# The second weight loaded and signed behind the first, its absolute sum on VectorE, and the first steps of three engines reordered

## The chip, the core and the metric

One core of one Trainium2 chip runs the whole program: TensorE (PE), VectorE (DVE), ScalarE (ACT), GpSimd (POOL) and SyncE (SP), each with its own stream of instructions, tied together by semaphores. The metric is the device time of one execution in microseconds (us).

## The reference

Two layers over 1024 tokens (32 x 32) of width 256. Layer 0 is a feed-forward network with ternary weights and 8-bit rounding; layer 1 is a mixture of 16 experts, 2 per token, with 2 shared experts. Only layer 0 is touched by the change:

```python
def _L0_cond_ref(x, subjects, weights, bias):
    w = weights[subjects]; b = bias[subjects]
    return jnp.einsum('bct,bcd->bdt', x, w) + b[:, :, None]

def simple_rms_norm(x, dim):
    rms = jnp.sqrt(jnp.mean(x * x, axis=-1, keepdims=True) + EPS_RMS)
    return x / rms * dim ** (-0.5)
def activation_quant(x):
    scale = 127.0 / jnp.clip(jnp.max(jnp.abs(x), axis=-1, keepdims=True), EPS_Q)
    return jnp.clip(jnp.round(x * scale), -128, 127) / scale
def weight_quant(w):
    return jnp.sign(w) * jnp.mean(jnp.abs(w))
def bit_linear(x, w, b, dim_in):
    return jnp.einsum('bsd,od->bso', activation_quant(simple_rms_norm(x, dim_in)), weight_quant(w)) + b

h = bit_linear(x, w1, b1, 256)       # w1: 1024 x 256
h = jax.nn.gelu(h, approximate=False)
h = bit_linear(h, w2, b2, 1024)      # w2: 256 x 1024
...
x = x + _L0_ffn_ref(_L0_cond_ref(x, ...), ...)
x = x + _L1_ffn_ref(_L1_cond_ref(x, ...), ...)
```

## The kernel before

The 1024 rows are 8 tiles of 128 (`NT`). Every engine's program is written out by hand, so the order of the code is the order on the engine. SyncE and ScalarE also issue the DMAs, each on a queue of its own.

Front (layer 0), per tile g. Two setups for all tiles: for each weight the sum of absolute values per partition goes into `wabs`, TensorE's `mean(n)` adds it over the partitions with a matrix of ones (semaphore `t_mean`), and VectorE's `mean` copies it to `wmean`; ScalarE's Sign makes the bf16 weights `w1s`, `w2s`. The weights land side by side in `raw`: w1 from ScalarE's queue (line 440), w2 from SyncE's (line 266), which stands there behind 16 small DMAs `blk<-table`, the conditions' matrices of tiles 2 to 5, and b1's.

- `condition0(p)` on TensorE: f32 products for tiles 2p and 2p+1 (blk x x_sb into S); `rows0(p)` on ScalarE copies them out as h0 (line 448) and squares them with an accumulated sum (line 451).
- `scaled0(p)` on VectorE: maxima of both tiles (line 606), the scale (612, 613) and the variance (626). `quantised0(g)` on GpSimd (340) rounds h0; `inverse_root` (329) is its power of -0.5.
- `turn0(g)` on TensorE transposes the rounded tile (854); `taken0(g)` on VectorE makes bf16 `qT` of it (639); `up0(g)` on TensorE is the product with w1s, 4 matmuls of 512 columns into M[0].
- `pre1(g)` on VectorE scales that and adds b1 (686); every second one is led by `factor` (632). ScalarE: Gelu (491) and sum of squares (493). VectorE: maximum (707) and scale. GpSimd: `quantised1(g)` (345). TensorE: `turn1(g)` (934), 8 transposes. ScalarE: `quantised(g)` copies them out as qT (475). TensorE: `down0(g)` with w2s. VectorE: `rows1(g)` (694).
- Then per tile `condition1`, `rows_out` (469), `turny` (944), `out_turned` (479), `logits`, which lead into layer 1.

The main loop of all engines runs over `i in STEPS` (0 to 7) with fixed lags: step i has pre1(i+1), taken0(i+2) and the maximum of tile i on VectorE; Gelu(i) and quantised(i-1) on ScalarE; down0(i-2), up0(i+2), turn1(i-1) on TensorE; quantised0(i+3) and quantised1(i) on GpSimd. `FRONT_H0 = {0: 2, 1: 3}` puts rows0(2) and rows0(3) into steps 0 and 1 on ScalarE, and `FRONT_SCALE = {0: 2, 2: 3}` puts scaled0(2) and scaled0(3) into steps 0 and 2 on VectorE; tiles 4 and 5 belong to p = 2.

The absolute sum of w2 is on ScalarE in step 0, in two halves, after Gelu(0) and ahead of rows0(2):

```python
                if i == 0:
                    act.wait_ge(d_w2, 16)
                    for k in range(2):
                        nc.scalar.activation(junk[:, :], raw[:, (2 + k) * F1:(3 + k) * F1], ACT.Abs, accum_out=wabs[:, 1 + k:2 + k]).then_inc(a_abs, 1)
```

Behind the front come the choice of experts (to about 84 us), 31 steps of expert products (84 to 131 us) and the combination (to the end). Their code is not touched.

Of the kernel before, what the change touches and what calls it, by code (L numbers as in the profile page):

```python
# [5 lines left out]
P = 128  # L6
# [38 lines left out]
def adaln_moe(nc, x, idx, idxrow, table0, tab0, table1, w1t, b1, w2t, b2, wa, wshared, bshared, wfirst, wlast, bdown, out):  # L45
# [4 lines left out]
    with ctx:  # L50
# [39 lines left out]
        wabs = sb("wabs", [P, 3])  # L90
# [94 lines left out]
        def group(names):  # L185
# [15 lines left out]
        a_sign, a_abs, a_h0, a_sq0, a_gelu, a_sq1, a_q1, a_y, a_yT, a_aff, a_shg, a_gl, a_xrT, a_scaled, a_ends, a_sig, a_comb = group(  # L201
            "a_sign a_abs a_h0 a_sq0 a_gelu a_sq1 a_q1 a_y a_yT a_aff a_shg a_gl a_xrT a_scaled a_ends a_sig a_comb")
# [45 lines left out]
        def _(sp):  # L248
# [17 lines left out]
            sp.dma_start(w2_sb, w2t.rearrange("(k p) o -> p k o", p=P)).then_inc(d_w2, 16)  # L266
# [32 lines left out]
        def _(pool):  # L299
# [137 lines left out]
        def _(act):  # L437
            act.dma_start(tab0_sb[:, :, :], tab0).then_inc(d_tab, 16)
            act.dma_start(x_sb[:, 0:HALF, :], x[0:HALF * P].rearrange("(g p) d -> p g d", p=P)).then_inc(d_x[0], 16)
            act.dma_start(w1_sb, w1t.rearrange("(k p) o -> p k o", p=P)).then_inc(d_w1, 16)  # L440
            act.dma_start(x_sb[:, HALF:NT, :], x[HALF * P:].rearrange("(g p) d -> p g d", p=P)).then_inc(d_x[1], 16)
# [23 lines left out]
            nc.scalar.activation(w1s[:, :, :], w1_sb, ACT.Sign).then_inc(a_sign, 1)  # L465
            rows0(1)
# [20 lines left out]
            for i in STEPS:  # L487
# [77 lines left out]
        def _(dve):  # L565
# [133 lines left out]
            for i in STEPS:  # L699
# [10 lines left out]
                if i % 2:  # L710
                    variance(1, i // 2, F1)
# [448 lines left out]
```

## Time and profile before

| | us |
|---|---|
| median of 3 runs | 157.35 |
| the 3 runs | 157.89, 155.54, 157.35 |
| the profiled execution | 154.59 |
| its span | 152.9 |
| VectorE / ScalarE / TensorE / GpSimd busy | 92.3 / 73.0 / 121.2 / 76.1 |

The profile is one execution. Its span runs from the first instruction to the last. The timeline gives for each group of instructions its start and duration, the engine, the line of the kernel and the tiles (written <- read), and in brackets how long the engine had been idle and what released it. `PEld` is TensorE's loading of weights. The clock column is the share of full TensorE clock that was granted.

### The profile page before, as it was taken

What the parts mean: (1) busy time and instruction counts of PE and PEld (TensorE: products, weight loads), DVE (VectorE), ACT (ScalarE), POOL (GpSimd) and SP (SyncE); (2) the same over time, 40 slices, a digit from 0 to 9 for tenths busy, and PEclk for the clock granted to TensorE, in tenths of its full rate; (3) what the DMA queues carried; (4) which work ended last, traced back from release to release, by engine and by line L of the source; (5) the groups of instructions that cost most, each with busy time, mean ns of one, the idle gap of its engine ahead of it and who ended that gap; (6) DMA issues with size and microseconds to landing.
All of it is one profiled execution on the core that took longest, in us unless ns stands there. A gap on an engine that the chain in (4) does not pass through costs nothing.

```text
span 152.9 us, 2895 instructions
## 1 busy us (share of the span) xinstructions
PE 121.2 (79%) x767; PEld 96.5 (63%) x767; DVE 92.3 (60%) x237; ACT 73.0 (48%) x147; POOL 76.1 (50%) x119
## 2 busy tenths in 40 slices
PE   0528628675998799899998999999599999999900
PEld 0206314553665678667886999999499999755500
DVE  2783738789889656738682156755366566522293
ACT  1382599599597996318112544544122222202400
POOL 7640124667685759506065766550027677710830
PEclk9999996999999999999999999999999999999995
DMA  4983600001994012100088389886738883228625
GB/s 141 374 254 74 217 7 8 7 12 21 302 377 180 0 36 71 47 22 0 4 246 307 88 277 276 241 271 179 192 91 277 271 270 111 90 73 303 246 94 180
DMA packets 15980, 23.83 MB, mean 156 GB/s; under 512 B 4811, under 2 KB 9181, under 8 KB 15837
## 3 DMA queue, kind: packets, MB, share of 16 engines
q1 hardware_dynamic: 12237, 16.04, 34.5%
q0 software_dynamic: 1536, 4.20, 8.0%
q10 hardware_dynamic: 2192, 3.41, 6.2%
q8 instruction: 7, 0.11, 0.3%
q14 instruction: 8, 0.07, 0.1%
HBM read 19.44 MB, written 4.19 MB: 155 GB/s over the span
## 4 chain that ended last, share of the span: by engine, by line
PE 58%; DVE 13%; issue 13%; ACT 7%; DMA 5%; POOL 2%; DVEq 0%; ACTq 0%
PE M L827 25%; PE S L827 16%; PE T L827 11%; DMA stage<-y_rows,token 4%; ACT stage L491 3%; DVE stats L707 2%; PE T L1040 2%; PE M L934 2%; DVE x_sb L812 2%; DVE stats L632 2%; DVE wabs L617 1%; DMA idx_sb<-idx 1%; DVE qT L639 1%; ACT qT L475 1%; ACT yT_sb L479 1%
## 5 line engine op out<-in xcount | busy, mean ns | idle before, releaser
L827 PEld LDWEIGHTS M<-raw,wnow 128*128 128x128 f32 x248 | 32.2, 191 | 3.7 <-issue 2.3
L827 PE MATMUL M<-raw,wnow 128*128 x248 | 32.9, 276 | 1.7 <-issue 1.7
L427 POOL DMA_INDIRECT token_out<-rr,dest x16 | 15.4, 965 | 17.5 <-DVE rr L781 16.3
L541 ACT ACTIVATE stage<-M,wnow 128x128 f32<-128x128 f32 x31 | 11.4, 368 | 24.4 <-PE M L827 23.2
L773 DVE SCALAR_TENSOR_TENSOR stage<-M,wnow,stage 128x128 f32<-128x128 f32 x31 | 10.9, 350 | 17.7 <-ACT stage L541 16.6
L420 POOL DMA_INDIRECT stage<-y_rows,token x16 | 15.5, 971 | 12.1 <-PE T L1040 6.0
L827 PE MATMUL S<-x_sb,blk 128*128 128x256 f32 x32 | 12.7, 508 | 8.9 <-DVE blk L586 5.6
L827 PE MATMUL S<-wdown,stage 128*128 x62 | 18.4, 380 | 0.0
L781 DVE SCALAR_TENSOR_TENSOR rr<-S,mask,rr 128x256 f32 x31 | 15.0, 483 | 4.1 <-PE S L827 3.3
L827 PEld LDWEIGHTS S<-x_sb,blk 128*128 128x128 f32 x32 | 6.5, 239 | 11.6 <-issue 7.7
L345 POOL TENSOR_SCALAR stage<-stage,stats 128x1024 f32<-128x1024 f32 x8 | 9.0, 1122 | 9.4 <-DVE stats L613 9.4
L827 PE MATMUL M<-w1s,qT 128*128 128x512 bf16 x32 | 9.1, 411 | 3.8 <-DVE qT L639 3.1
L707 DVE TENSOR_REDUCE stats<-stage 128x1 f32<-128x1024 f32 x8 | 9.7, 1214 | 3.7 <-ACT stage L491 3.7
L686 DVE SCALAR_TENSOR_TENSOR stage<-M,stats,b_sb 128x1024 f32<-128x1024 f32 x8 | 10.3, 1282 | 1.5 <-PE M L827 0.9
L475 ACT ACTIVATE qT<-M 128x1024 bf16<-128x1024 f32 x8 | 8.2, 1022 | 5.9 <-PE M L934 5.8
L827 PE MATMUL S<-w2s,qT 128*128 128x256 bf16 x64 | 8.3, 273 | 1.6 <-ACT qT L475 1.6
L827 PEld LDWEIGHTS S<-wdown,stage 128*128 128x128 f32 x62 | 9.5, 192 | 0.1
L491 ACT ACTIVATE stage<-stage 128x1024 f32<-128x1024 f32 x8 | 8.5, 1058 | 1.5 <-DVE stage L686 1.5
L759 DVE TENSOR_TENSOR x_sb<-x_sb,T 128x256 f32<-128x256 f32 x8 | 3.4, 421 | 9.5 <-PE T L827 9.5
L827 PE MATMUL T<-wsh,stage 128*128 128x256 f32 x32 | 8.9, 402 | 0.0
L340 POOL TENSOR_SCALAR rq<-h,stats 128x256 f32<-128x256 f32 x8 | 3.8, 484 | 10.0 <-DVE stats L613 10.0
L534 ACT ACTIVATE raw<-T 128x256 f32<-128x256 f32 x16 | 6.1, 384 | 5.5 <-PE T L1040 5.5
(163 smaller groups left out, 230.9 us busy)
## 6 DMA issues: line engine op xcount, KB each, us to landing
wnow<-wfirst SPq DMA_DIRECT2D x31, 257.0 KB, 3.7
wdown<-wlast SPq DMA_DIRECT2D x1, 2048.0 KB, 9.8
x_sb<-x ACTq DMA_DIRECT2D x2, 512.0 KB, 5.6
raw<-w1t ACTq DMA_DIRECT2D x1, 1024.0 KB, 6.6
raw<-w2t SPq DMA_DIRECT2D x1, 1024.0 KB, 5.4
y_rows<-y_sb SPq DMA_DIRECT2D x8, 128.0 KB, 1.8
wdown<-token_out SPq DMA_DIRECT2D x4, 256.0 KB, 5.0
wdown<-token_out ACTq DMA_DIRECT2D x4, 256.0 KB, 5.3
```

What stands on the lines that cost most here:

```text
L345: nc.gpsimd.tensor_scalar(hid[:, g % HIDS, :], hid[:, g % HIDS, :], st[1][:, SCALE, g:g + 1], MAGIC, ALU.mult, ALU.add).then_inc(p_rq1, 1)
L420: nc.gpsimd.indirect_dma_start(xr[:, w % RING, :], None, y_rows, bass.IndirectOffsetOnAxis(ap=token[:, w:w + 1], axis=0)).then_inc(d_xr[w ...
L427: nc.gpsimd.indirect_dma_start(token_out, bass.IndirectOffsetOnAxis(ap=dest[:, w:w + 1], axis=0), rr[:, w, :], None).then_inc(d_sent, 16)
L475: nc.scalar.activation(qT1[:, g % QBUF, :, :], Q, ACT.Copy, bias=-MAGIC).then_inc(a_q1, 1)
L491: nc.scalar.activation(hid[:, i % HIDS, :], pre[:, i % 2, :], ACT.Gelu).then_inc(a_gelu, 1)
L534: nc.scalar.activation(xrT[:, w, :, :], T_f(w % 2, KD), ACT.Copy).then_inc(a_xrT, 1)
L541: nc.scalar.activation(gl[:, t % 2, :], M[1 - t % 2][:, 0:P], ACT.Gelu, bias=wnow[:, t % AHEAD, GB:GB + 1]).then_inc(a_gl, 1)
L686: nc.vector.scalar_tensor_tensor(pre[:, g % 2, :], M[0][:, :], st[0][:, DEQ, g:g + 1], b1_sb[:, :], ALU.mult, ALU.add).then_inc(v_pre, 1)
L707: nc.vector.tensor_reduce(st[1][:, AMAX, i:i + 1], hid[:, i % HIDS, :], AX.X, ALU.max, apply_absolute_value=True).then_inc(v_max1, 1)
L773: nc.vector.scalar_tensor_tensor(gT[:, t % 3, :], M[1 - t % 2][:, 512:512 + P], wnow[:, t % AHEAD, UB:UB + 1], gl[:, t % 2, :], ALU.add, A ...
L781: nc.vector.scalar_tensor_tensor(here, S[t % 2][:, 0:D], mask[:, t:t + 1], here, ALU.mult, ALU.add).then_inc(v_acc, 1)
L827: return nc.tensor.matmul(o, l, r, start=start, stop=stop)
```

## The change

Five edits, all in the front:

- w2's DMA is issued on ScalarE's queue right behind w1's, ahead of the second half of x and of b2, and no longer on SyncE's.
- ScalarE signs w2 right behind w1, ahead of rows0(1). Its two Abs passes are gone; VectorE sums w2 with one reduction, in front of the main loop. `wabs` has two columns, and TensorE's `mean(1)` is one matmul.
- TensorE: mean(0) between turn0(0) and turn0(1); up0(0) ahead of condition0(1) and up0(1) ahead of condition0(2); in the loop turn1(i-1) ahead of up0(i+2), and mean(1) ahead of turn0(4).
- VectorE: mean(0) between taken0(0) and taken0(1); scaled0(2) and scaled0(3) behind the maximum of their step; mean(1) ahead of rows1.
- GpSimd: in steps 0 and 2 the inverse root of layer 0 behind quantised1. The counts that the engines wait for (`VARS`, `POWS`) follow.

```diff
@@ sync
             blocks(0, blk0, table0, N0 - 1, 4, d_blk0)
-            sp.dma_start(w2_sb, w2t.rearrange("(k p) o -> p k o", p=P)).then_inc(d_w2, 16)
             blocks(0, blk0, table0, N0 - 1, 6, d_blk0)
@@ gpsimd
             for i in STEPS:
-                if i in FRONT_SCALE:
-                    inverse_root(0, FRONT_SCALE[i])
                 if 4 <= i + 3 < NT:
                     quantised0(i + 3)
                 quantised1(i)
                 if i % 2:
                     inverse_root(1, i // 2)
+                if i in FRONT_SCALE:
+                    inverse_root(0, FRONT_SCALE[i])
@@ scalar
             act.dma_start(w1_sb, w1t.rearrange("(k p) o -> p k o", p=P)).then_inc(d_w1, 16)
+            act.dma_start(w2_sb, w2t.rearrange("(k p) o -> p k o", p=P)).then_inc(d_w2, 16)
             act.dma_start(x_sb[:, HALF:NT, :], x[HALF * P:].rearrange("(g p) d -> p g d", p=P)).then_inc(d_x[1], 16)
@@
             nc.scalar.activation(w1s[:, :, :], w1_sb, ACT.Sign).then_inc(a_sign, 1)
+            act.wait_ge(d_w2, 16)
+            nc.scalar.activation(w2s[:, :, :], w2_sb, ACT.Sign).then_inc(a_sign, 1)
             rows0(1)
@@
-                if i == 1:
-                    act.wait_ge(d_w2, 16)
-                    nc.scalar.activation(w2s[:, :, :], w2_sb, ACT.Sign).then_inc(a_sign, 1)
-                if i == 0:
-                    act.wait_ge(d_w2, 16)
-                    for k in range(2):
-                        nc.scalar.activation(junk[:, :], raw[:, (2 + k) * F1:(3 + k) * F1], ACT.Abs, accum_out=wabs[:, 1 + k:2 + k]).then_inc(a_abs, 1)
-                        act.wait_ge(a_abs, k + 1)
@@ vector
-            def weight_sum():
-                dve.wait_ge(d_w1, 16)
-                nc.vector.tensor_reduce(wabs[:, 0:1], w1_sb.rearrange("p k o -> p (k o)"), AX.X, ALU.add, apply_absolute_value=True).then_inc(v_abs, 1)
+            def weight_sum(n):
+                dve.wait_ge((d_w1, d_w2)[n], 16)
+                nc.vector.tensor_reduce(wabs[:, n:n + 1], (w1_sb, w2_sb)[n].rearrange("p k o -> p (k o)"), AX.X, ALU.add,
+                                        apply_absolute_value=True).then_inc(v_abs, 1)
@@
-            weight_sum()
+            weight_sum(0)
             taken0(0)
+            mean(0, D)
             taken0(1)
-            mean(0, D)
+            weight_sum(1)
@@
                 if i + 2 < NT:
                     taken0(i + 2)
-                if i in FRONT_SCALE:
-                    scaled0(FRONT_SCALE[i])
                 dve.wait_ge(a_gelu, i + 1)
...
                 if i % 2:
                     variance(1, i // 2, F1)
+                if i in FRONT_SCALE:
+                    scaled0(FRONT_SCALE[i])
+                if i == 1:
+                    mean(1, F1)
                 if i >= 2:
                     rows1(i - 2)
-                if i == 1:
-                    mean(1, F1)
@@ tensor
             turn0(0)
+            mean(0)
             turn0(1)
-            condition0(1)
-            mean(0)
             pe.wait_ge(a_sign, 1)
             up0(0)
+            condition0(1)
+            up0(1)
             condition0(2)
-            up0(1)
             turn0(2)
@@
                 if i >= 2:
                     down0(i - 2)
+                if i >= 1:
+                    turn1(i - 1)
                 if i + 2 < NT:
                     up0(i + 2)
-                if i >= 1:
-                    turn1(i - 1)
+                if i == 1:
+                    mean(1)
...
                 if 4 <= i + 3 < NT:
                     turn0(i + 3)
-                if i == 1:
-                    mean(1)
```

The first place is TensorE, from the first transposes to the first steps of the main loop. `T<-ident_f,rq` are the transposes turn0 (854), `T<-wabs,ones_f` is a mean, `S<-x_sb,blk` is condition0, `M<-w1s,qT` is up0 and `M<-ident_f,stage` is turn1 (934). Before:

```order
L854 MATMUL T<-ident_f,rq 128x128 x4
L827 MATMUL S<-x_sb,blk 128x256 x2
L827 MATMUL T<-wabs,ones_f 128x1
L827 MATMUL M<-w1s,qT 128x512 x4
L827 MATMUL S<-x_sb,blk 128x256 x2
L827 MATMUL M<-w1s,qT 128x512 x4
L854 MATMUL T<-ident_f,rq 128x128 x4
L827 MATMUL S<-x_sb,blk 128x256 x2
L827 MATMUL M<-w1s,qT 128x512 x8
L934 MATMUL M<-ident_f,stage 128x128 x8
L854 MATMUL T<-ident_f,rq 128x128 x2
L827 MATMUL T<-wabs,ones_f 128x1 x2
```

In the changed kernel (823 is what was line 827, 844 was 854, 925 was 934):

```order
L844 MATMUL T<-ident_f,rq 128x128 x2
L823 MATMUL T<-wabs,ones_f 128x1
L844 MATMUL T<-ident_f,rq 128x128 x2
L823 MATMUL M<-w1s,qT 128x512 x4
L823 MATMUL S<-x_sb,blk 128x256 x2
L823 MATMUL M<-w1s,qT 128x512 x4
L823 MATMUL S<-x_sb,blk 128x256 x2
L844 MATMUL T<-ident_f,rq 128x128 x4
L823 MATMUL S<-x_sb,blk 128x256 x2
L823 MATMUL M<-w1s,qT 128x512 x4
L925 MATMUL M<-ident_f,stage 128x128 x8
L823 MATMUL M<-w1s,qT 128x512 x4
```

The mean moved between the first two turn0, each of the first two up0 moved ahead of one condition0, and the eight transposes of turn1 moved between up0(2) and up0(3), which stood side by side.

The second place is VectorE behind scaled0(0), up to the maxima of tiles 2 and 3. `wabs<-raw` is a weight's sum, `qT<-T` is taken0, `wmean<-T` is mean, `stage<-M,stats,b_sb` is pre1 and `stats<-h` are the maxima in scaled0. Before:

```order
L617 TENSOR_REDUCE wabs<-raw 128x1
L639 TENSOR_SCALAR qT<-T 128x256 x2
L621 TENSOR_SCALAR wmean<-T 128x1
L632 SCALAR_TENSOR_TENSOR stats<-stats,wmean 128x2
L686 SCALAR_TENSOR_TENSOR stage<-M,stats,b_sb 128x1024
L606 TENSOR_REDUCE stats<-h 128x1 x2
```

In the changed kernel (611 was 617, 634 was 639, 616 was 621, 627 was 632, 682 was 686, 600 was 606):

```order
L611 TENSOR_REDUCE wabs<-raw 128x1
L634 TENSOR_SCALAR qT<-T 128x256
L616 TENSOR_SCALAR wmean<-T 128x1
L634 TENSOR_SCALAR qT<-T 128x256
L611 TENSOR_REDUCE wabs<-raw 128x1
L627 SCALAR_TENSOR_TENSOR stats<-stats,wmean 128x2
L682 SCALAR_TENSOR_TENSOR stage<-M,stats,b_sb 128x1024
L600 TENSOR_REDUCE stats<-h 128x1 x2
```

The sum of the second weight came in ahead of the first pre1, and the mean moved ahead of the second taken0.

The third place is VectorE from pre1(1) to the first instructions of step 1. `stats<-stage` is the maximum of a hidden tile (707). Before:

```order
L686 SCALAR_TENSOR_TENSOR stage<-M,stats,b_sb 128x1024
L639 TENSOR_SCALAR qT<-T 128x256
L606 TENSOR_REDUCE stats<-h 128x1 x2
L612 TENSOR_SCALAR stats<-stats 128x2
L613 RECIPROCAL stats<-stats 128x2
L626 TENSOR_SCALAR stats<-stats 128x2
L707 TENSOR_REDUCE stats<-stage 128x1
L612 TENSOR_SCALAR stats<-stats 128x1
L613 RECIPROCAL stats<-stats 128x1
L632 SCALAR_TENSOR_TENSOR stats<-stats,wmean 128x2
L686 SCALAR_TENSOR_TENSOR stage<-M,stats,b_sb 128x1024
```

In the changed kernel (701 was 707, 606 was 612, 607 was 613, 621 was 626):

```order
L682 SCALAR_TENSOR_TENSOR stage<-M,stats,b_sb 128x1024
L634 TENSOR_SCALAR qT<-T 128x256
L701 TENSOR_REDUCE stats<-stage 128x1
L606 TENSOR_SCALAR stats<-stats 128x1
L607 RECIPROCAL stats<-stats 128x1
L600 TENSOR_REDUCE stats<-h 128x1 x2
L606 TENSOR_SCALAR stats<-stats 128x2
L607 RECIPROCAL stats<-stats 128x2
L621 TENSOR_SCALAR stats<-stats 128x2
L627 SCALAR_TENSOR_TENSOR stats<-stats,wmean 128x2
L682 SCALAR_TENSOR_TENSOR stage<-M,stats,b_sb 128x1024
```

The maximum of hidden tile 0 and its scale moved ahead of scaled0(2), the two maxima over h0 with their three followers.

## Rows read from the trace of the kernel before

**Rows 1.** the page's head: span and instructions

```profile
span 152.9 us, 2895 instructions
```

**Rows 2.** windows by stage: busy time (instructions) of each engine, granted clock, DMA

```profile
core 0: us, PE busy (x) PEld busy (x) DVE busy (x) ACT busy (x) POOL busy (x), PEclk, DMA share, GB/s
...
16.10:51.20 35.10, 25.30 (x154) 16.93 (x153) 27.96 (x61) 28.59 (x48) 20.66 (x28) 0.95 0.36 114
```

**Rows 3.** timeline, VectorE's waits: start, us, engine, line, operation, [idle before, releaser]

```profile
16.13 1.28 DVE L686 SCALAR_TENSOR_TENSOR stage<-M,stats,b_sb 128x1024 f32<-128x1024 f32 x1 [0.88 <-PE M L827]
...
22.65 0.78 DVE L606 TENSOR_REDUCE stats<-h 128x1 f32<-128x256 f32 x2 [2.41 <-ACT h L448]
...
24.03 1.21 DVE L707 TENSOR_REDUCE stats<-stage 128x1 f32<-128x1024 f32 x1
...
26.21 1.28 DVE L686 SCALAR_TENSOR_TENSOR stage<-M,stats,b_sb 128x1024 f32<-128x1024 f32 x1 [0.46 <-DVE stats L632]
...
30.39 0.16 DVE L621 TENSOR_SCALAR wmean<-T 128x1 f32<-128x1 f32 x1 [0.99 <-PE T L827]
...
33.64 1.22 DVE L707 TENSOR_REDUCE stats<-stage 128x1 f32<-128x1024 f32 x1 [0.33 <-ACT stage L491]
...
42.40 1.22 DVE L707 TENSOR_REDUCE stats<-stage 128x1 f32<-128x1024 f32 x1 [0.80 <-ACT stage L491]
...
51.15 1.22 DVE L707 TENSOR_REDUCE stats<-stage 128x1 f32<-128x1024 f32 x1 [1.13 <-ACT stage L491]
```

**Rows 4.** timeline, ScalarE around the wait of 2.41 us

```profile
19.78 1.06 ACT L503 ACTIVATE stage<-raw 128x1024 bf16<-128x1024 f32 x1
...
22.14 0.84 ACT L448 ACTIVATE h<-S,side 128x256 f32<-128x256 f32 x2
...
26.22 1.91 ACT L499 ACTIVATE w2s<-raw 128x2048 bf16<-128x2048 f32 x1
```

**Rows 5.** timeline, one turn of the later loop: VectorE, TensorE, TensorE's reader

```profile
37.70 0.41 DVE L639 TENSOR_SCALAR qT<-T 128x256 bf16<-128x256 f32 x1
...
38.17 1.04 PE L827 MATMUL M<-w1s,qT 128*128 128x512 bf16 x4 [0.66 <-DVE qT L639]
...
40.12 1.02 ACT L475 ACTIVATE qT<-M 128x1024 bf16<-128x1024 f32 x1 [1.74 <-PE M L934]
```

**Rows 6.** timeline, VectorE in the first 15 us

```profile
9.46 2.27 DVE L617 TENSOR_REDUCE wabs<-raw 128x1 f32<-128x2048 f32 x1
...
12.91 0.42 DVE L639 TENSOR_SCALAR qT<-T 128x256 bf16<-128x256 f32 x1 [0.84 <-PE T L854]
...
14.84 0.16 DVE L621 TENSOR_SCALAR wmean<-T 128x1 f32<-128x1 f32 x1 [1.50 <-PE T L827]
```

**Rows 7.** timeline and DMA issues: the two weights' transfers

```profile
1.72 0.53 ACTq L440 DMA_DIRECT2D raw<-w1t  x1
...
raw<-w1t ACTq DMA_DIRECT2D x1, 1024.0 KB, 6.6
raw<-w2t SPq DMA_DIRECT2D x1, 1024.0 KB, 5.4
```

**Rows 8.** windows of the first 12 us, columns as in rows 2

```profile
5.00:8.00 3.00, 2.29 (x4) 1.00 (x4) 2.28 (x8) 0.56 (x2) 1.63 (x12) 1.00 1.01 378
8.00:12.00 4.00, 0.66 (x2) 0.29 (x2) 3.40 (x6) 3.21 (x6) 1.63 (x3) 1.00 0.71 211
```

**Rows 9.** timeline, GpSimd: quantising one tile's hidden rows

```profile
35.34 1.12 POOL L345 TENSOR_SCALAR stage<-stage,stats 128x1024 f32<-128x1024 f32 x1 [0.78 <-DVE stats L613]
```

**Rows 10.** timeline and windows, TensorE's f32 products at both levels of the clock

```profile
15.86 1.03 PE L827 MATMUL S<-x_sb,blk 128*128 128x256 f32 x4
...
22.72 2.04 PE L827 MATMUL S<-x_sb,blk 128*128 128x256 f32 x4 [1.92 <-issue]
...
24.55 1.56 PE L827 MATMUL M<-w1s,qT 128*128 128x512 bf16 x4
...
22.50:25.50 3.00, 2.78 (x7) 1.72 (x8) 2.60 (x8) 2.90 (x8) 0.69 (x1) 0.50 0.05 7
```

More of the change, by code:

```diff
@@ L89, in adaln_moe @@
         w2s = sb("w2s", [P, KF, D], bf16)
-        wabs = sb("wabs", [P, 3])
+        wabs = sb("wabs", [P, 2])
         wmean = sb("wmean", [P, 2])
@@ L200, in adaln_moe @@
         v_res = sems("v_res", NT)
-        a_sign, a_abs, a_h0, a_sq0, a_gelu, a_sq1, a_q1, a_y, a_yT, a_aff, a_shg, a_gl, a_xrT, a_scaled, a_ends, a_sig, a_comb = group(
-            "a_sign a_abs a_h0 a_sq0 a_gelu a_sq1 a_q1 a_y a_yT a_aff a_shg a_gl a_xrT a_scaled a_ends a_sig a_comb")
+        a_sign, a_h0, a_sq0, a_gelu, a_sq1, a_q1, a_y, a_yT, a_aff, a_shg, a_gl, a_xrT, a_scaled, a_ends, a_sig, a_comb = group(
+            "a_sign a_h0 a_sq0 a_gelu a_sq1 a_q1 a_y a_yT a_aff a_shg a_gl a_xrT a_scaled a_ends a_sig a_comb")
         t_mean, t_c0, t_turn0, t_turn1, t_turny, t_mm1, t_mm2, t_c1, t_logit, t_count, t_place, t_ends, t_named, t_pairs = group(
@@ L221, in adaln_moe @@
         for i in STEPS:
+            if i % 2:
+                VARS[1, i // 2] = len(VARS) + 1
             if i in FRONT_SCALE:
                 VARS[0, FRONT_SCALE[i]] = len(VARS) + 1
+        for i in STEPS:
             if i % 2:
-                VARS[1, i // 2] = len(VARS) + 1
-        for i in STEPS:
+                POWS[1, i // 2] = len(POWS) + 1
             if i in FRONT_SCALE:
                 POWS[0, FRONT_SCALE[i]] = len(POWS) + 1
-            if i % 2:
-                POWS[1, i // 2] = len(POWS) + 1
         def logit_bank(q):
@@ L829, in mean @@
             def mean(n):
-                if n == 0:
-                    pe.wait_ge(v_abs, 1)
-                    mm(T[1][:, 0:1], ones_f[:, :], wabs[:, 0:1]).then_inc(t_mean, 1)
-                else:
-                    pe.wait_ge(a_abs, 2)
-                    for k in range(2):
-                        last = mm(T[1][:, 256:257], ones_f[:, :], wabs[:, 1 + k:2 + k], k == 0, k == 1)
-                    last.then_inc(t_mean, 1)
+                pe.wait_ge(v_abs, n + 1)
+                mm(T[1][:, n * 256:n * 256 + 1], ones_f[:, :], wabs[:, n:n + 1]).then_inc(t_mean, 1)
             def condition0(p):
```

## The prediction

> **What bounds the kernel now.** I read the page first, then the windows by stage, then the timeline of the front, engine by engine. The profiled execution spans 152.9 us [rows 1] and took 154.59 us in all, so 1.7 us lie around the span. Its total is below the median of the runs shown (157.35 us), inside the same scatter of about 2 us. I make the sum on the profiled execution and subtract it from the median.
>
> The change touches the front only: the first feed-forward network, about 0 to 58 us. From VectorE's first pre-activation (line 686, call it pre1(0)) at 16.13 us to its maximum for tile 6 (line 707) at 51.15 us are 35.0 us. The window over that stretch shows VectorE busy for 27.96, ScalarE for 28.59, TensorE for 25.30 and GpSimd for 20.66 us [rows 2]. Nobody is full, but two engines are near it. So the question is which waits of VectorE sit on the chain. Six of them are in rows 3: 2.41, 0.46, 0.99, 0.33, 0.80 and 1.13, together 6.12 us. With the 27.96 busy that is 34.1 of the 35.0; the last 0.9 are gaps between instructions that depend on each other.
>
> The largest, 2.41 us at 22.65, waits for h0 of tiles 4 and 5 [rows 3]. ScalarE makes them only at 22.14, because its two absolute sums over the second weight stand ahead from 19.78 on [rows 4]. Behind the waiting instruction on VectorE stands the maximum of hidden tile 0, at 24.03 [rows 3], though its Gelu came out before ScalarE began those sums. The next two (0.46 and 0.99) follow from it: TensorE got tiles 4 and 5 late and the second weight's mean later still, and ScalarE spent another 1.91 us at 26.22 on the second sign [rows 4].
>
> The last three waits are of another kind. In the later turns TensorE does up0 before turn1, and up0 has to wait for VectorE's qT. Rows 5 show it: qT is taken at 37.70, up0 runs at 38.17 for 1.04 us, then come the transposes of the hidden rows, and ScalarE, idle for 1.74 us, starts their copy at 40.12. GpSimd had finished those hidden rows at 36.46 (35.34 plus 1.12, rows 9).
>
> **The change, part by part.**
>
> The second sum goes from ScalarE to VectorE. Removed from ScalarE: two passes of 1.06 us, the first in rows 4, each with its accumulator read; from 19.78 to the start of h0 at 22.14 they fill 2.36 us. Added on VectorE: one reduction over the same number of elements as the first weight's, 2.27 us [rows 6]. It stands ahead of pre1(0). What hides it is idle time that VectorE has there now: 0.84 ahead of 12.91, 1.50 ahead of 14.84 [rows 6] and 0.88 ahead of 16.13 [rows 3], in all 3.22 us. Walked in the new order: the first sum ends at 11.73. TensorE's mean comes right behind turn0(0) and I give it 0.9 us, so its copy on VectorE is at 12.6 to 12.8; turn0(1) follows, and the second qT is taken from 13.2 to 13.6. The second sum then runs from 13.6 to 15.9, the 0.2 us factor to 16.1, and pre1(0) starts at 16.15 against 16.13 before. Cost of this edit at the front: nothing. Without that cover it would be 2.27.
>
> The second weight's transfer moves from SyncE's queue to ScalarE's, behind w1 and ahead of the second half of x and b2. It must land by 13.6, when VectorE wants it. w1 is issued at 1.72 and lands 6.6 us later, at 8.3 [rows 7]. From 5 to 8 us the DMA engines move 378 GB/s [rows 8]. The lower bound is therefore 8.3 + 1.05 MB / 378 GB/s = 11.1. The upper bound: from 8 to 12 us they move 211 GB/s for 4 us, 0.84 MB, which is all that was left; with 1.05 MB more and everything finishing together, it is 8 + 1.89/0.378 = 13.0. Both are ahead of 13.6, so I take no wait. x's second half and b2 land by 13.0 too, and are first wanted by condition0(2) at about 18.6 and later. The bias b1, on SyncE's queue, is wanted at 15.9. On SyncE one issue less brings the blocks of the later tiles a little sooner, and nobody waits for them. On ScalarE the extra issue, 0.53 us like w1's [rows 7], comes while the engine is all but idle: 0.56 us busy from 5 to 8 us [rows 8].
>
> The Trainium skill ("DMA: Bandwidth & Descriptors", Queues, rings and completion order) says each DMA engine takes turns, packet by packet, between the queues that have work. By it b1 on SyncE's queue would share with w2 on ScalarE's and w2 would land near my upper bound, 0.6 us before it is wanted; by strict order it would be near the lower. The sum is the same by either.
>
> The second sign moves ahead of rows0(1) on ScalarE: 1.91 us [rows 4]. ScalarE is idle there, since rows0(1) waits for TensorE. The first sign ends at 11.3, w2 is there at 11.1 to 13.0, so the second ends by 14.9. TensorE goes from turn0(1), done at 13.2, through up0(0) at half clock, 1.56 [rows 10], to condition0(1), whose first tile then comes at about 15.8. Rows0(1) ends at about 18, so the first Gelu moves from right behind pre1(0) (16.13 + 1.28, 17.4) to 18.1. VectorE wants it at 20.6: hidden.
>
> The orders. With scaled0(2) behind the maximum of tile 0, VectorE's walk is: pre1(0) to 17.4; up0(1) behind it to 18.5 (1.04, rows 5); pre1(1) 18.6 to 19.9, as before; then qT of tile 2. Its transposes now stand behind condition0(2), 1.03 us at full clock [rows 10], so VectorE waits 0.3 us where it waited 2.41, and takes it at 20.2 to 20.6. The maximum of tile 0 starts at 20.6 (24.03 before), scaled0(2) follows to 23.7, and up0(2) is done at 23.4 behind condition0(3), so pre1(2) starts at 23.9 (26.21 before): 2.3 us gained, and the 0.46 is gone. The mean leaves 0.2 of the 0.99. Then turn1 ahead of up0: hidden rows of a tile are transposed as soon as GpSimd has them, its 1.12 us [rows 9] after VectorE's scale, and in each turn of my walk that is about 1 us before the qT for which up0 waits. So up0 loses nothing and ScalarE gets its copy some 2 us sooner. The waits of 0.33 and 0.80 go. Of the 1.13 some 0.7 stay, as ScalarE is then the one that is full. GpSimd's swapped inverse root is 0.7 us ahead of the maximum's user or behind it; it had 14 us idle here, I take nothing. For small hand-overs that my walk meets on the way I leave 0.5.
>
> Sum: 6.12 minus what stays (0.3 + 0.2 + 0.7 + 0.5 = 1.7) is 4.4 us. Behind 51 us the order of all engines is as before, and everything there hangs on this chain, so the gain is kept. 154.59 becomes 150.2, and the median 157.35 becomes 153.0. The forecast's own range is a gain of 3.0 (another 1.4 of the waits stays) to 5.6 (the 0.7 and the 0.5 go too): 151.8 to 154.4.
>
> **The rivals.**
>
> *The later turns keep their pace.* Each turn is a ring over four engines, and ScalarE with its 28.59 us busy is as full as VectorE. If turn1 first only moves its waiting elsewhere, the 0.33, the 0.80 and the 1.13 stay and the gain is 4.4 minus 1.5, or 2.9: 154.5. For it: both engines are near full. Against it: ScalarE's own 1.74 us of idleness in rows 5 hangs on up0 alone.
>
> *TensorE falls to half clock in the front.* From 22.5 to 25.5 the granted clock is 0.50, the lower of 1.2 and 2.4 GHz [rows 10], after an engine that had been mostly idle. There two condition products take 2.04 us instead of 1.03, and up0 1.56 [rows 10] instead of 1.04 [rows 5]. In the new order the same stretch is busier, and I count it at full clock. If the clock falls all the same, up0(2) ends 1.5 us later, pre1(2) 1.1 later, and the gain is 3.3: 154.1. The Trainium skill ("TensorE: Matmul & The Clock Gate", HAM oscillation) warns that short bursts of matmuls between waits make the clock fall again and again.
>
> *Slower: the second weight comes late.* VectorE's reduction waits for w2 with the whole chain behind it, and ScalarE's sign with rows0(1) behind it. Each microsecond past 13.6 is one lost. The gain is used up at 13.6 + 4.4 = 18.0, about where w2 lands today from its late issue; a landing at 20 gives 2 us slower, 159.4. For it: w2 takes 5.4 us [rows 7] even with little beside it. Against it: both bounds above are 5 us away from that point.
>
> *Nothing comes out of it*, 157.35: a later stage takes the gain back. I see no row for it, since the stages behind are chained through the data.
>
> **How the numbers follow.** Chances: forecast 0.58, later turns keep their pace 0.18, half clock 0.12, late weight 0.06, nothing 0.06. About 2% (3.1 us) is what a measurement of this kernel can tell from no change, so faster means below 154.2. The forecast's case lies there nine times in ten and the half-clock case about half: 0.60 faster. The pace case, the nothing case, and the remainders of the others make 0.33 within 2%. The late weight counts as slower, with a little for its milder forms: 0.07. The range reaches from 151.0 (a gain of the forecast's upper end, with the runs' scatter) to 156.2, which takes in half clock and pace with their scatter, and leaves out the late weight, nothing, and a little of the tails.
>
> **What would show it.** In the changed profile: w2's landing before 13.6 and no idle time ahead of the second reduction; pre1(0) at 16.1 to 16.2; the maximum of tile 0 at about 20.6; pre1(2) near 23.9 with the granted clock still 1.00; ScalarE's copy of the hidden rows right behind its other work with no 1.7 us of idleness; the maximum of tile 6 at about 46.7. The prediction is wrong if pre1(0) comes a microsecond late, if VectorE's idle time from there to tile 6 is still above 3.5 us, or if these rows are early and the end is not.

## The result, and the profile after

| | before | changed |
|---|---|---|
| median, us | 156.81 (4 runs) | 152.45 (4 runs) |
| lowest to highest | 155.54 to 157.89 | 149.30 to 155.76 |
| the profiled execution, its span | 154.59, 152.9 | 151.16, 149.4 |

The ratio is 0.965, with a 95% interval of 0.9581 to 0.972: faster by 3.5%, against the 2.8% that were forecast. (The ratio leaves out two executions of the changed kernel, at 153.75 and 155.76 us, whose mean granted clock was 0.93; the median has them in.) Measured a second time, beside later experiments, its four runs took 148.86, 149.57, 152.77 and 155.43 us against a median of 156.52 for the kernel before: 3.4% at the medians.

The head of the page and the clock line of the changed kernel. Each digit of the clock line is the granted TensorE clock in a fortieth of the span:

```profile
span 149.4 us, 2886 instructions
...
PEclk9999999996999999599999999999999999999955
```

The windows by stage, cut at VectorE's maximum of tile 6; the columns are those of [rows 2]:

```profile
16.10:46.80 30.70, 24.88 (x153) 17.98 (x155) 28.44 (x61) 26.59 (x48) 20.32 (x27) 0.94 0.29 87
46.80:80.00 33.20, 31.12 (x200) 25.10 (x197) 19.52 (x70) 15.38 (x31) 16.11 (x24) 0.95 0.32 109
```

VectorE is busy for 28.44 of the 30.7 us there; before it was 27.96 of 35.1 [rows 2]. The timeline of VectorE in front of the loop (line 611 is a weight's sum, 616 the mean, 634 qT, 682 pre1):

```profile
9.46 2.27 DVE L611 TENSOR_REDUCE wabs<-raw 128x1 f32<-128x2048 f32 x1
...
12.41 0.16 DVE L616 TENSOR_SCALAR wmean<-T 128x1 f32<-128x1 f32 x1 [0.35 <-PE T L823]
13.01 0.42 DVE L634 TENSOR_SCALAR qT<-T 128x256 bf16<-128x256 f32 x1 [0.44 <-PE T L844]
13.35 2.27 DVE L611 TENSOR_REDUCE wabs<-raw 128x1 f32<-128x2048 f32 x1
...
15.79 1.28 DVE L682 SCALAR_TENSOR_TENSOR stage<-M,stats,b_sb 128x1024 f32<-128x1024 f32 x1
```

The DMA issues of the front, with size and us from issue to landing, and ScalarE's first rows from the timeline (ACTq is its own issuing):

```profile
raw<-w1t ACTq DMA_DIRECT2D x1, 1024.0 KB, 5.8
raw<-w2t ACTq DMA_DIRECT2D x1, 1024.0 KB, 8.4
...
b_sb<-b SPq DMA_DIRECT2D x1, 512.0 KB, 6.2
```

```profile
2.28 0.49 ACTq L440 DMA_DIRECT2D raw<-w2t  x1
...
3.73 1.86 ACTq L442 DMA_DIRECT2D b_sb<-b  x1
5.61 1.28 ACT L462 ACT_TABLE_LOAD   x1 [5.61 <-issue]
6.91 0.20 ACT L462 ACTIVATE warm<-ones_f 128x1 f32<-128x1 f32 x1
```

The second sum starts at 13.35 with no idle time ahead of it, and pre1(0) at 15.79, 0.34 us ahead of before [rows 3]. From there to the maximum of tile 6 (701 is the maximum of a hidden tile; the rows below are the maximum of tile 0, pre1(2), pre1(5) and the maximum of tile 6):

```profile
19.82 1.21 DVE L701 TENSOR_REDUCE stats<-stage 128x1 f32<-128x1024 f32 x1
...
23.08 1.28 DVE L682 SCALAR_TENSOR_TENSOR stage<-M,stats,b_sb 128x1024 f32<-128x1024 f32 x1
```

```profile
36.72 1.28 DVE L682 SCALAR_TENSOR_TENSOR stage<-M,stats,b_sb 128x1024 f32<-128x1024 f32 x1 [1.34 <-PE M L823]
...
45.92 1.22 DVE L701 TENSOR_REDUCE stats<-stage 128x1 f32<-128x1024 f32 x1
```

Of the six waits of rows 3, together 6.12 us, none is left, and one new one is there: 1.34 us ahead of 36.72. The maximum of tile 6 starts at 45.92 instead of 51.15, 5.2 us earlier. Two stretches of TensorE at half clock stand in the windows (TensorE alone; the third number from the end is the granted clock, so 0.66 is about 3.4 of the 5 us at half clock):

```profile
32.00:37.00 5.00, 5.00 (x27) 0.66 0.06 11
...
60.00:64.00 4.00, 4.00 (x25) 0.57 0.00 1
```

The first makes the 1.34. TensorE's timeline there shows the eight transposes of turn1 in 1.91 us (1.04 at full clock) and up0 behind them, for which pre1(5) at 36.72 waits:

```profile
33.16 1.91 PE L925 MATMUL M<-ident_f,stage 128*128 128x128 f32 x8
34.87 1.81 PE L823 MATMUL M<-w1s,qT 128*128 128x512 bf16 x4
```

The second lies in the choice of experts and costs 1.5 us: the first transposes of the expert stage start at 80.41 instead of 84.14, only 3.7 us earlier, and in another execution of the changed kernel, which has no such stretch there (r2_after_again, below), at 78.91. The end is 3.5 earlier. Before, changed, and changed in that other execution:

```profile
84.14 0.41 PE L1040 MATMUL T<-ident_f,stage 128*128 128x128 f32 x2 [0.79 <-DMA stage<-y_rows,token]
80.41 0.41 PE L1031 MATMUL T<-ident_f,stage 128*128 128x128 f32 x2 [0.79 <-DVE stage L654]
78.91 0.41 PE L1031 MATMUL T<-ident_f,stage 128*128 128x128 f32 x2 [0.79 <-DVE stage L654]
```

### The profile page after: what moved, and what is told of

Same layout as the page of the kernel before. It is cut to its first block, busy times and chain, and to the rows that moved or that the text cites. A ratio compares the mean times of both kernels' runs of the same rounds, so it can differ in the third digit from the quotient of the medians.

```text
span 149.4 us, 2886 instructions
## 1 busy us (share of the span) xinstructions
PE 122.4 (82%) x763; PEld 98.1 (66%) x765; DVE 94.5 (63%) x238; ACT 70.4 (47%) x143; POOL 76.0 (51%) x119
## 4 chain that ended last, share of the span: by engine, by line
PE 65%; DVE 17%; issue 9%; ACT 4%; POOL 1%; DMA 1%; DVEq 0%; ACTq 0%
PE M L823 28%; PE S L823 18%; PE T L823 13%; DVE stats L701 3%; DVE wabs L611 2%; PE T L1031 2%; PE M L925 2%; DVE x_sb L808 2%; DMA idx_sb<-idx 1%; ACT stage L493 1%; DVE stats L606 1%; PE T L935 1%; DVE stage L682 1%; DVE qT L634 1%; DVE stats L600 1%
## 5 line engine op out<-in xcount | busy, mean ns | idle before, releaser
L419 POOL DMA_INDIRECT stage<-y_rows,token x16 | 15.5, 970 | 12.1 <-PE T L1031 6.0
L823 PE MATMUL S<-x_sb,blk 128*128 128x256 f32 x32 | 11.7, 474 | 8.4 <-DVE blk L580 5.6
L925 PE MATMUL M<-ident_f,stage 128*128 128x128 f32 x64 | 9.3, 292 | 0.7 <-POOL stage L344 0.7
L823 PE MATMUL M<-yT_sb,wsh 128*128 128x256 f32 x32 | 9.2, 435 | 0.0
L925 PEld LDWEIGHTS M<-ident_f,stage 128*128 128x128 f32 x64 | 7.9, 151 | 1.5 <-issue 0.8
```

The source lines that it names most:

```text
L419: nc.gpsimd.indirect_dma_start(xr[:, w % RING, :], None, y_rows, bass.IndirectOffsetOnAxis(ap=token[:, w:w + 1], axis=0)).then_inc(d_xr[w ...
L823: return nc.tensor.matmul(o, l, r, start=start, stop=stop)
L925: last = nc.tensor.transpose(Q[:, k, :], hid[:, g % HIDS, k * P:(k + 1) * P], ident_f[:, :])
```

## Experiments

The reading that tells most is the start of VectorE's maximum of tile 6 (51.15 before, 45.92 changed): it lies ahead of whatever the clock does later. It is read from one profiled execution of each kernel, and stretches at half clock ahead of it move it too. All ratios are to the kernel before, with their 95% intervals.

**The two halves of the change.** The weight's part alone, in the old orders (the DMA behind w1's on ScalarE's queue instead of SyncE's, the sign behind the first sign, the sum on VectorE):

```diff
@@ the kernel before
+            act.dma_start(w2_sb, w2t.rearrange("(k p) o -> p k o", p=P)).then_inc(d_w2, 16)
...
+            nc.scalar.activation(w2s[:, :, :], w2_sb, ACT.Sign).then_inc(a_sign, 1)
...
             taken0(1)
             mean(0, D)
+            weight_sum(1)
```

> The kernel before with the weight's part of the change alone: w2's DMA behind w1's, its sign behind the first, its sum on VectorE behind mean(0); all orders as before. My theory (what counts are VectorE's waits from its first pre-activation to its maximum of tile 6): mean(0) stays behind condition0(1), about 14.8 us, so the sum runs 15.0 to 17.3 and pre1(0) starts near 17.5, 1.4 us later than before; against that ScalarE is rid of its sums and its later sign, so the wait of 2.41 us shrinks under 1. The maximum of tile 6 at 49.5 to 50 us (51.15 before, 45.92 with the change), the whole 1 to 2 us faster than before. The rival, that the weight's part is all of the gain and the orders are decoration, wants tile 6 at 46 to 46.5 and the whole 5 us faster.

```profile
17.48 1.28 DVE L682 SCALAR_TENSOR_TENSOR stage<-M,stats,b_sb 128x1024 f32<-128x1024 f32 x1
```

```profile
28.72 0.16 DVE L616 TENSOR_SCALAR wmean<-T 128x1 f32<-128x1 f32 x1 [0.76 <-PE T L823]
...
32.25 1.22 DVE L703 TENSOR_REDUCE stats<-stage 128x1 f32<-128x1024 f32 x1 [0.60 <-ACT stage L493]
...
41.01 1.22 DVE L703 TENSOR_REDUCE stats<-stage 128x1 f32<-128x1024 f32 x1 [0.79 <-ACT stage L493]
...
49.76 1.22 DVE L703 TENSOR_REDUCE stats<-stage 128x1 f32<-128x1024 f32 x1 [1.13 <-ACT stage L493]
```

Pre1(0) at 17.48, tile 6 at 49.76, ratio 0.9889 (0.9793 to 0.9984). As expected: the 2.41 us are gone, but 1.35 of it went to the later pre1(0), and the waits of the later turns are all there again (0.60, 0.79, 1.13). The rival, that the weight's part is all of the gain, wanted 46 to 46.5 and is out.

The orders alone, with the DMA, the Abs passes and the sign where they were:

> The changed kernel with the weight's part undone: w2's DMA on SyncE's queue, two Abs passes on ScalarE in step 0 and the sign in step 1; all new orders kept. My theory: pre1(0) is about 1 us earlier than before (mean and up0 earlier, no sum ahead of it), the maximum of tile 0 no longer waits for h0 of tiles 4 and 5, but up0(2) still stands behind condition0(3), which stands behind ScalarE's Abs, so pre1(2) comes near 25 to 26; turn1 first gives another 1.5. The maximum of tile 6 at 48 to 49.5 us, the whole 2 to 3 us faster than before. The rival, that the orders are all of the gain, wants it at 46 to 46.5.

```profile
19.23 1.20 DVE L706 TENSOR_REDUCE stats<-stage 128x1 f32<-128x1024 f32 x1
...
22.74 0.78 DVE L606 TENSOR_REDUCE stats<-h 128x1 f32<-128x256 f32 x2 [1.92 <-ACT h L448]
...
26.46 1.28 DVE L687 SCALAR_TENSOR_TENSOR stage<-M,stats,b_sb 128x1024 f32<-128x1024 f32 x1 [2.13 <-issue]
```

Tile 6 at 49.94, ratio 0.9821 (0.9744 to 0.9898). The maximum of tile 0 is early (19.23), and the waits come back behind it, 1.92 for h0 and 2.13 for up0(2). I expected 48 to 49.5; about 7 us at half clock in this execution, around 24 and 38 us, are the likely rest. At tile 6 neither half explains the result: 1.4 and 1.2 us by themselves, 5.2 together. How much of the difference is a true interaction is not shown by these two runs: the halves' clocks differ, and in the whole times they are 1.1% and 1.8% faster, which with their intervals can still add up to the 3.5%.

**Each order undone in the changed kernel.** First up0 ahead of turn1 again, then scaled0 ahead of the maximum:

```diff
@@ e3_up_first, TensorE
-                if i >= 1:
-                    turn1(i - 1)
                 if i + 2 < NT:
                     up0(i + 2)
+                if i >= 1:
+                    turn1(i - 1)
@@ e4_scale_first, VectorE (GpSimd's inverse_root and the counts likewise)
                     taken0(i + 2)
+                if i in FRONT_SCALE:
+                    scaled0(FRONT_SCALE[i])
                 dve.wait_ge(a_gelu, i + 1)
```

> The changed kernel with one order undone: up0(i+2) ahead of turn1(i-1) again in TensorE's loop. My theory: ScalarE's copy of the hidden rows hangs on up0 and so on VectorE's qT again, waits of 0.8 to 1.5 us come back ahead of the copy and of VectorE's later maxima, in all 1.5 us: the maximum of tile 6 at 47.2 to 47.8 us instead of 45.92. The rival, that each turn is limited by VectorE's or ScalarE's own work whatever TensorE does first, wants 45.9 to 46.2.

> The changed kernel with one order undone: scaled0(2) and scaled0(3) ahead of the maximum of their step on VectorE, GpSimd's inverse roots where they were. My theory: with the Abs passes gone from ScalarE, h0 of tiles 4 and 5 is there at about 20.8, VectorE comes at 19.9, so only 0.9 of the 2.41 us comes back, and the maximum of tile 0 is at about 22.2 rather than 19.82, turn1(0) later by the same; the maximum of tile 6 at 46.5 to 47.5 us instead of 45.92. The rival, that this order alone carries the 2.41 us, wants 48 to 48.5.

```profile
51.31 1.22 DVE L701 TENSOR_REDUCE stats<-stage 128x1 f32<-128x1024 f32 x1 [1.12 <-ACT stage L493]
```

Tile 6 at 51.31 and 46.48; ratios 0.9819 (0.9729 to 0.9909) and 0.958 (0.9492 to 0.9668). The second is as expected, a small loss in this reading. The first is far outside: 5.4 us, not 1.5. But its record has TensorE at half clock from 28 to nearly 35 us, the other has none, and in both the slow products of the start last until about 21 us and pre1(1) comes 0.9 us later than in the changed kernel. So order and clock are mixed in both readings.

**The clock.** The changed kernel once more, and then with products that nobody reads where TensorE waits:

> The changed kernel once more, unaltered. Two theories on why its maximum of tile 6 was early by 5.2 us and its expert products by only 3.7: by the first, TensorE's granted clock falls at places that differ from one execution to the next, so this execution's record puts the half-clock stretches elsewhere than at 33 to 36.5 and 60 to 64 us, and the two times move by 1 to 1.5 us with them. By the second the order of the work sets the places, and they come again at the same two, within half a microsecond.

```profile
32.00:37.00 5.00, 5.00 (x27) 0.66 0.06 11
...
60.00:64.00 4.00, 3.77 (x34) 1.00 0.00 1
```

The first stretch is there again to the digit, and tile 6 at 45.90; the second is not there, and the expert stage is 1.5 us earlier. So one theory holds for each: the first place is the same in both executions, the second was there in one of the two. Over the eight executions of this kernel the times run from 148.9 us at a mean clock of 0.986 to 155.8 at 0.934.

```diff
@@ e8_fill, TensorE
+            def fill(n):
+                for k in range(n):
+                    mm(T[1][:, 256:384], ones_f[:, :], ones_f[:, :])
+            fill(14)
             condition0(0)
+            fill(9)
...
             turn0(0)
+            fill(6)
             mean(0)
...
             condition0(1)
+            pe.wait_ge(v_mean, 1)
+            fill(6)
             up0(1)
@@ in the loop: fill(4) ahead of up0(3), fill(10) ahead of condition1(0)
```

> The changed kernel with 49 small products of ones (128 x 128, f32, into a PSUM bank that is free there, read by nobody) where TensorE waits in the front: 14 ahead of condition0(0), 9 behind it, 6 behind turn0(0), 6 ahead of up0(1), 4 ahead of up0(3), 10 ahead of condition1(0). If TensorE's half clock is what costs in the front, they make the first products run at full clock: condition0(0) takes 1.1 instead of 2.3 us, and since ScalarE waits for it, everything comes 0.5 to 1 us sooner; no half-clock stretch between 16 and 50 us; the maximum of tile 6 at 44.5 to 45.5 us. If the clock is not on the chain there, the time stays as it is, or is up to 0.5 us longer for the products that run into the next one.

```profile
1.11 6.04 PE L823 MATMUL T<-ones_f 128*128 128x128 f32 x28 [1.11 <-DVE ones_f L569]
6.98 1.03 PE L823 MATMUL S<-x_sb,blk 128*128 128x256 f32 x4
```

```profile
15.64 1.28 DVE L682 SCALAR_TENSOR_TENSOR stage<-M,stats,b_sb 128x1024 f32<-128x1024 f32 x1
...
35.14 1.28 DVE L682 SCALAR_TENSOR_TENSOR stage<-M,stats,b_sb 128x1024 f32<-128x1024 f32 x1
...
44.57 1.22 DVE L701 TENSOR_REDUCE stats<-stage 128x1 f32<-128x1024 f32 x1
```

In TensorE's rows (line 823 stands for all products; each f32 product is two instructions, so x28 are the first 14) the first condition products take 1.03 instead of 2.29 us, at 6.98. None of VectorE's rows from pre1(0) to tile 6 has a wait any more; tile 6 is at 44.57. Ratio 0.9494 (0.9427 to 0.9561), 148.28 us: the fastest median but one of all versions, at the cost of 49 products whose result is thrown away. In this pair of executions the half clock of the front was worth 1.35 us at tile 6 (45.92 to 44.57), and is on the chain. In the whole time the gain is smaller than the medians say. The changed kernel measured beside it had a median of 151.17 us, but two of its four runs, 152.77 and 155.43, had mean clocks of 0.954 and 0.934. Its other two, 149.57 and 148.86 at 0.967 and 0.986, stand against 147.56 to 149.10 at 0.967 to 0.980 here: about 0.9 us on average, less than these runs can tell apart. That the products prevent the runs at a low clock is not shown either: the two versions below that carry them have one such run each (156.54 at 0.948, 155.07 at 0.937).

**The orders at full clock.** The same two orders undone in this version:

> The version with the small products of ones, and up0(i+2) ahead of turn1(i-1) again in TensorE's loop. Without these products the undone order put the maximum of tile 6 at 51.31 us, with eight microseconds at half clock among them; with them in both, the order stands alone. My theory prices it at 1.5 to 3 us at full clock: tile 6 at 46.1 to 47.6 us instead of 44.57. The rival, that the clock made all of the earlier loss, wants 44.6 to 45.0.

```profile
26.82 1.03 ACT L477 ACTIVATE qT<-M 128x1024 bf16<-128x1024 f32 x1 [3.26 <-PE M L934]
...
29.54 1.06 ACT L493 ACTIVATE stage<-stage 128x1024 f32<-128x1024 f32 x1
```

```profile
15.85 1.28 DVE L682 SCALAR_TENSOR_TENSOR stage<-M,stats,b_sb 128x1024 f32<-128x1024 f32 x1
...
30.64 1.22 DVE L701 TENSOR_REDUCE stats<-stage 128x1 f32<-128x1024 f32 x1 [1.95 <-ACT stage L493]
...
49.20 1.22 DVE L701 TENSOR_REDUCE stats<-stage 128x1 f32<-128x1024 f32 x1 [1.13 <-ACT stage L493]
```

Tile 6 at 49.20, 4.6 us later than 44.57, with a granted clock of 1.00 from 16 us to tile 6; 0.2 of it is a later start, pre1(0) at 15.85 instead of 15.64, so the order is worth 4.4; ratio 0.9841 (0.9776 to 0.9906). This is what decides on my largest error. ScalarE's copy of tile 0's hidden rows comes at 26.82 after 3.26 us of idleness (23.72 in the version with turn1 first). Behind that copy on ScalarE stand rows0(3) and Gelu(2), now at 29.54 instead of 26.44, and VectorE's maximum of tile 2 waits 1.95 us for it. So the maximum of tile 2 is 2.9 us later (27.74 with turn1 first), 2.7 without the later start, all from step 1, and the later turns add 1.7.

> The version with the small products of ones, and scaled0 ahead of the maximum of its step again on VectorE, with GpSimd's inverse roots where they were. At full clock h0 of tiles 4 and 5 is there at about 20.1, VectorE comes at 19.75, so it waits 0.4 us and the maximum of tile 0 starts at about 21.4 instead of 19.67; turn1(0) and what follows it on ScalarE are 1.7 later. If that matters, tile 6 is 0.5 to 1.5 us later than 44.57; if VectorE's sum of work alone sets the pace, only by the 0.4.

```profile
15.38 1.28 DVE L682 SCALAR_TENSOR_TENSOR stage<-M,stats,b_sb 128x1024 f32<-128x1024 f32 x1
...
20.91 1.21 DVE L703 TENSOR_REDUCE stats<-stage 128x1 f32<-128x1024 f32 x1
...
45.98 1.22 DVE L703 TENSOR_REDUCE stats<-stage 128x1 f32<-128x1024 f32 x1
```

Tile 6 at 45.98, 1.4 us later; as pre1(0) is 0.3 earlier here (15.38), the order is worth 1.7; ratio 0.9559 (0.9501 to 0.9617). The maximum of tile 0 comes at 20.91 instead of 19.67 and the loss persists; the sum of VectorE's work alone does not set the pace.

**Where the second weight comes late, and whose engine sums it.**

```diff
@@ e5_late_w2: the DMA on SyncE's queue at its old place
@@ e6_abs_scalar, ScalarE
             nc.scalar.activation(w2s[:, :, :], w2_sb, ACT.Sign).then_inc(a_sign, 1)
+            for k in range(2):
+                nc.scalar.activation(junk[:, :], raw[:, (2 + k) * F1:(3 + k) * F1], ACT.Abs, accum_out=wabs[:, 1 + k:2 + k])
@@ VectorE
             taken0(1)
-            weight_sum(1)
```

> The changed kernel with w2's DMA back on SyncE's queue behind the blocks of tiles 4 and 5, where it lands at about 18.3 us. This is the rival that I put on the slower side: VectorE's sum waits with everything behind it, and ScalarE's sign with rows0(1). By it the sum runs from 18.3 to 20.6, pre1(0) starts at 20.7 instead of 15.8, and the maximum of tile 6 is at 50.5 to 51.5 us: the whole gain is gone, the time within 1 us of the kernel before. Were there slack behind pre1(0), it would be a good part of the gain that stays, 48 to 49.5 us.

```profile
18.08 2.29 DVE L611 TENSOR_REDUCE wabs<-raw 128x1 f32<-128x2048 f32 x1 [4.65 <-DMA raw<-w2t]
...
20.53 1.28 DVE L682 SCALAR_TENSOR_TENSOR stage<-M,stats,b_sb 128x1024 f32<-128x1024 f32 x1
```

VectorE waits 4.65 us for w2's DMA, pre1(0) is at 20.53, tile 6 at 51.23, and the ratio is 0.9956 (0.9911 to 1.0001). Pre1(0) is 4.7 us later than in the changed kernel and tile 6 is 5.3 later, with the half clock at another place (20 to 26 us). So the rival's mechanism is real, about one for one, and gives all of the gain back; the change avoids it by the early DMA.

> The changed kernel with the second weight's sum back on ScalarE, but right behind the second sign, where ScalarE is idle from 13.1 to 15.6 us, and no sum on VectorE ahead of pre1(0). If what mattered was the place of the sum and not its engine, the two passes (2.4 us) fit that idle time, pre1(0) moves from 15.8 to 14.8 and the maximum of tile 6 is at 44.9 to 45.9 us at full clock, the whole up to 1 us faster than the changed kernel. If the engine mattered, VectorE being the freer one, rows0(1) comes late, and the time is 1 to 2 us above the changed kernel's.

```profile
14.23 0.22 DVE L630 SCALAR_TENSOR_TENSOR stats<-stats,wmean 128x2 f32<-128x2 f32 x1 [0.80 <-DMA b_sb<-b]
14.71 1.28 DVE L684 SCALAR_TENSOR_TENSOR stage<-M,stats,b_sb 128x1024 f32<-128x1024 f32 x1 [0.26 <-PE M L825]
```

Pre1(0) at 14.71, tile 6 at 44.80, ratio 0.9505 (0.9443 to 0.9567), 148.57 us. The engine did not matter, as long as the sum stands ahead of the loop: right behind the sign, ScalarE is idle. That this version is better than the changed kernel is not shown. Its 1.1 us at tile 6 (45.92 to 44.80) are less than the 1.34 that the changed kernel lost there at half clock, of which this execution has none; against the version with products, at full clock as well, tile 6 is 0.2 later though pre1(0) is 0.9 earlier. The first of these two rows shows the next in the way: VectorE waits 0.80 for b1.

> The two versions that were faster than the changed kernel put together: the small products of ones, and the second weight's sum on ScalarE right behind the second sign. With the products up0(0) is done at 13.7, but VectorE's first factor waits for b1 until 14.1, so pre1(0) starts at 14.5, 1.1 us ahead of 15.64. ScalarE, whose sums run to 15.3, is then 1.2 us late with rows0(1), ahead of which it waited 0.95. If both gains add, tile 6 is at 43.5 us and the whole at 147 us. If ScalarE's late rows0(1) takes it back, tile 6 is at 44.3 to 44.8 and the whole as with the products alone, 148.

> The same with 10 instead of 14 products of ones ahead of condition0(0). The 14 ran until 6.98 us and put condition0(0) 1.4 us behind its data. With 10, at 0.43 us each, they end at 5.4 and condition0(0) starts at 5.6. If the clock is up by then, both condition products are done at 7.2 instead of 8.0 and everything comes up to 0.4 us sooner. If it is not, the first runs at half clock and the gain is nothing, and a half-clock stretch may come back later in the front.

Together (14 products first): tile 6 at 43.88, ratio 0.9492 (0.9426 to 0.9558), 148.18 us. With 10 ahead of condition0(0): 44.14, ratio 0.9574 (0.9491 to 0.9657), so no gain from the shorter run-up. In both, VectorE's first factor waits for b1 with 1.5 us of idleness (until 14.20 and 14.42 us), so what TensorE and ScalarE do sooner cannot move pre1(0). Tile 6 gains 0.7 us over the products alone, but the whole is the same within the interval; the two gains do not add in the time. e6, e8 and e9 are each about 5% faster than the kernel before. Their intervals lie below the changed kernel's 0.9581 to 0.972, but that is one measurement of it; its runs at 148.86 and 149.57 us in the other lie among theirs. So which of these four is the fastest stays open.

## Why the prediction was right, and where not

The direction, the time (153.0 against 152.45) and the forecast case came out. Step by step:

- *The cover of the second sum: right.* It ran from 13.35 to 15.6 with no idle time ahead, and pre1(0) came at 15.79 (16.15 expected): mean and second qT were each 0.2 us sooner than I had walked.
- *The transfers: bounds missed, harmless.* w2's row says 8.4 us from an issue at 2.28, so 10.7; my lower bound was 11.1, because w1 itself landed at 7.5 rather than 8.3. b1 (issued at 7.9) took 6.2 us instead of 3.9 and landed at 14.1, outside the 13.0 that I gave to everything; it was wanted at 15.5. The Trainium skill ("DMA: Bandwidth & Descriptors", Queues, rings and completion order) has the engines take turns between queues, by which I had w2 near 13.0. The measurement differs: w2 came 3.2 us behind w1, 1.05 MB at about 330 GB/s, almost as if b1 were not there, and b1 paid. The trace's queue rows show it (share of 16 engines last; q10 is ScalarE's queue and q1 SyncE's, as w2's megabyte moved from q1 to q10 with the change), first from 9.0 to 11.0 us, then from 12.0 to 13.5:

```profile
q10 hardware_dynamic: 683, 0.68, 100.8%
q1 hardware_dynamic: 191, 0.02, 7.2%
...
q1 hardware_dynamic: 411, 0.49, 94.7%
q10 hardware_dynamic: 11, 0.01, 1.7%
```

b1's half megabyte moved when ScalarE's queue had all but emptied. Why SyncE's share was so small until then, no run here shows.
- *The extra DMA issue on ScalarE: mis-sized.* I had 0.53 us. With it in, the two issues behind it took 0.90 (x) and 1.86 us (b2) instead of 0.49 and 0.53, so the table load started at 5.61 instead of 3.36 and the warming activation ended at 7.1, where h0 begins. 2.25 us instead of 0.53, and the cover was just long enough; in the second execution it was 2.6, and the first h0 came at 7.37 instead of 7.02, but the second at 7.91 in both.
- *The waits of VectorE: right in kind, too cautious in size.* Of 6.12 us I left 1.7: 0.3 for tile 2's transposes, 0.2 for the mean, 0.7 for ScalarE at tile 6 and 0.5 for hand-overs. None of these appeared. 1.34 us of waiting were there for another reason: TensorE at half clock. So from pre1(2) to tile 6 I had 22.8 us, 1.4 of them for the mean, ScalarE and hand-overs, and 22.8 were measured, 1.34 of them for the clock. That agreement is luck.
- *What each order is worth: wrong.* The prediction booked 2.3 us at pre1(2) on moving scaled0 and the absolute sum, and 1.5 us on turn1 ahead of up0. Measured at full clock, turn1 first is worth 4.4 and scaled0's place 1.7. The step that failed is the one that says that turn1 first only takes away the 0.33, the 0.80 and part of the 1.13 of the later turns. It left out step 1, where up0(3) waits for a qT that stands on VectorE behind pre1(2), and where rows0(3) and Gelu(2) queue on ScalarE behind the copy that turn1(0) feeds. My walk used the new order there without asking what the old one would do to it.
- *The parts are hardly a sum.* At tile 6 they are 1.4 and 1.2 us alone and 5.2 together, though clocks differ there. What supports it at full clock is that undoing one order alone costs 4.4 of the 6.6 us at tile 6 that lie between the kernel before and the version with products. My reading, not shown by itself, is that the chain is a ring over four engines, and with one link freed the next one holds.
- *"The gain is kept" behind 51 us: wrong in this execution.* 5.2 us at tile 6 became 3.7 at the experts by 1.5 us of half clock at 60 to 64. The clock rival was the right mechanism at the wrong place: not at 22.5 to 25.5, where the clock stayed full as I had counted, but at 33 to 36 and sometimes at 60. In the profiled execution the two errors offset each other in part: 0.8 us more were gained at tile 6 than forecast, about 1.8 were lost behind it, and the gain was 3.4 us (154.59 to 151.16) where I had 4.4. That the medians differ by 4.4 all the same is luck, with runs from 149.30 to 155.76 us in them.
- *The slower rival* was measured and is true to its price, with w2 landing at 18.

The Trainium skill ("TensorE: Matmul & The Clock Gate", HAM oscillation) warns of a clock that falls when matmuls come in bursts with waits between them. The traces agree in part: after TensorE had waited 1.96 us ahead of 31.69, the clock fell at 33, and in the five kernels with products in the waits it stayed at 1.00 from 16 to 64 us. But e6_abs_scalar waited 2.41 us ahead of 31.76 and kept 1.00 too, e1_weight_only kept it through a wait of 2.56 us, and the fall at 60 came behind waits of under 0.5 us in one execution and not in the other. What sets the places is open.

## What to carry to other kernels

In a loop that is a ring over several engines, ask for each in-order queue which of two ready-at-different-times groups stands first, and put the one whose input is ready first ahead; then follow what queues behind its reader, as that is where the loss multiplies. A setup step that blocks an engine in the loop belongs into idle time ahead of the loop, and its data must be moved up with it: with w2's DMA left behind, the gain was nil. Test such edits together as well as one by one.

## What was not expected of the hardware

- Products without use ahead of the first real work and in its waits brought tile 6 forward by 1.35 us: at half clock the products of a pair of conditions take 1.8 to 2.3 us, at full clock 1.03. In the whole time about 0.9 us of it was seen beside the changed kernel's runs at like clocks, too little to be sure of.
- At the start TensorE ran at half speed while the record of the granted clock said 1.00: condition0(1) took 1.80 us at 14.40 in the changed kernel. The duration of a known product is the better witness there. In e3_up_first and e4_scale_first that slow phase lasted until about 21 us, in the changed kernel until about 16.
- One more 1 MB DMA on ScalarE's queue is not just another 0.5 us of issuing: the two issues behind it, of 512 and 128 KB, took 0.90 and 1.86 us, where each had taken about 0.5.
- b1's transfer, issued at 7.9 us on SyncE's queue as before, landed 2.3 us later with w2's megabyte on the other queue.
